# Head preparation in a fused attention and feed-forward kernel: key and value weights stacked in pairs of heads, one transpose for both

## The chip, the cores and the metric

The kernel runs on one core of one Trainium2 chip. The metric is the device time of one execution in microseconds (us), and the time of a kernel is the median of its runs.

## The reference, cut to what matters

The reference takes 128 batches of 32 tokens with 512 features. It mixes the tokens of each batch with a matrix chosen per batch, runs a latent attention with 32 heads on the result, adds it to the input, and then adds a feed-forward layer with per-batch adapters. Only the attention's weights are touched by the change:

```python
q_c = rmsnorm(hidden @ w_qa, g_qa)                  # 192 latent columns
q   = (q_c @ w_qb)                                  # per head: 128 plain + 64 rotary columns
kv  = hidden @ w_kva                                # 64 latent + 64 rotary columns
k_c = rmsnorm(kv[..., :64], g_kva)
kst = (k_c @ w_kvb)                                 # per head: 128 key columns, 128 value columns
...
out = softmax(q @ k.T * 192**-0.5) @ v
return out_of_all_heads @ w_o
```

The kernel never forms keys and values per head. It folds weights instead: for each head, the plain query weights (192 x 128) times the transposed key weights (128 x 64) give one 192 x 64 matrix, and the value weights (64 x 128) times the head's rows of `w_o` (128 x 512) give one 64 x 512 matrix. Both products need the head's 64 x 128 key and value weights turned, so that the 128 columns lie on the partitions.

## The kernel before, in words

Three functions follow one another: `prepare` (the first 170 us or so of the span), `attend`, and `feed_forward`. The change lies in `prepare` alone.

`prepare` runs 16 steps, each over 256 tokens (two tiles of 128). A step mixes and projects its tokens, and beside that it folds the weights of two heads; 32 heads take 16 steps. Four heads form a group, so a group is loaded every second step, and the even steps (j = 0, 2) scale a new group while the odd steps (j = 1, 3) don't. Steps come in rounds of four that are written out (`step(n, j)`), the first round outside the loop and the other three inside it. Each engine runs its own list of these steps, and semaphores tie the lists together.

TensorE (the function at L263) goes through a step in this order:

- `mix_tile` for both tiles (L269), into the two PSUM tiles `turn_ps[0]` and `turn_ps[1]`;
- `fold` of the two heads turned in the step before: key products (L321, L322), then value products (L326);
- `turn_tokens` of the step before (L292), which waits for the scaled projection `z` from ScalarE (L437);
- `turn_head` of the first head (L307 to L311), `project` of the first tile (L281 to L283, twelve matmuls), `turn_head` of the second head, `project` of the second tile.

`turn_head` reuses the two `turn_ps` tiles, so it waits until the low part of that tile has been taken by VectorE (`y_lo_done`, L492). It issues four transposes per head. Two turn the 128-row query tiles `q0` and `q1` (L307, L308). Two turn the 64-row key and value blocks, with a 64 x 64 corner of the identity (L310, L311):

```python
one = ident[KVR * gp:KVR * (gp + 1), KVR * gp:KVR * (gp + 1)]
pe.transpose(tp[:, 256:320], kv[gp][:, c:c + ND], one)
pe.transpose(tp[:, 320:384], kv[gp][:, c + ND:c + ND + VD], one).then_inc(turned, 1)
```

The tile `kv` is one 128-partition tile: even groups lie in partitions 0 to 63, odd groups in 64 to 127, each with 1,024 columns (four heads of 256). ScalarE copies the 384 columns of a turned head out of PSUM into `head_t[hd]` (`copy_head`, L399), and `fold` reads them one step later.

ScalarE's order in a step (L441): `split_y` of tile 0 (L393), `scale` of the step before (L436, L437), `split_y` of tile 1, `copy_head` of the first head (L399), `copy_turned` (L417, L418), `split_out` (L412), in odd steps `split_fold` (L406 to L408), in even steps `scale_group` (L366, L370), `copy_head` of the second head, `norms` of tile 0 (L424), in even steps `rope_high` (L380, L384), `norms` of tile 1, `roots` (L429). VectorE (L558) does `split_y` (L492), in even steps `scale_group` (L496 on `q1`, L497 on `kv`), the low parts, the key rotation (L540 to L542), the reciprocal norms (L552), and in even steps `rope_lo` (L492).

The queue of SP issues the loads of a group a step ahead of its use (`group`, L168): one DMA for `q0` (L171), two for `q1` (L173), one for `kv` (L175), then the stores of the turned tokens (L193 to L197), the rows of `w_o` (L179) and the tokens of the next step (L185). Each group has one semaphore, `group_in`, to which its four DMAs add 64; ScalarE and VectorE wait for all four (L365, L495).

Of the kernel before, what the change touches and what calls it, by code (L numbers as in the profile page):

```python
# [19 lines left out]
ALU = mybir.AluOpType  # L20
# [3 lines left out]
P = 128  # L24
# [5 lines left out]
NH, QR, KVR, RD, ND, VD = 32, 192, 64, 64, 128, 128  # L30
# [20 lines left out]
def wait_for(eng, sem, count):  # L51

    if not (isinstance(count, int) and count <= 0):
        eng.wait_ge(sem, count)


def prepare(nc, t, w, scratch):
# [10 lines left out]
    QC, KC = 4 * QK, 4 * (ND + VD)  # L68
    FOLD = NH * RD
    with ExitStack() as ctx:  # L70
        sb = lambda name, shape, dt=F32: ctx.enter_context(nc.sbuf_tensor(name, shape, dt))
        ps = lambda name, shape: ctx.enter_context(nc.psum_tensor(name, shape, F32))
        sem = lambda name: ctx.enter_context(nc.semaphore(name))
        ident = sb("ident_p", [P, P])

        q0 = [sb(f"q0{i}", [P, QC]) for i in range(2)]
        q1 = [sb(f"q1{i}", [P, QC]) for i in range(2)]
        kv_both = sb("kv", [P, KC])
        kv = [kv_both[KVR * i:KVR * (i + 1), :] for i in range(2)]
        wo = [sb(f"wo{i}", [P, 4, D]) for i in range(2)]  # L80
        head_t = [sb(f"head_t{i}", [P, 384]) for i in range(2)]
        hi_tmp = sb("hi_tmp", [P, 2, 256], F32R)
        gains = sb("gains", [P, 3])
# [24 lines left out]
        fold_ps = ps("fold_ps", [P, 2, 4, RD])  # L108
        out_ps = ps("out_ps", [P, D])
# [5 lines left out]
        group_in = [sem(f"group_in{i}") for i in range(2)]  # L115
# [6 lines left out]
        turned = sem("turned")  # L122
# [27 lines left out]
        w_qb, w_kvb, w_o = t["L0_attn_w_qb"], t["L0_attn_w_kvb"], t["L0_attn_w_o"]  # L150
# [11 lines left out]
        def heads_of(n, j):  # L162

            return 2 * n + (j - 1) // 2, (j - 1) // 2 % 2, 2 * ((j - 1) % 2)

        @block.sync
        def _(sp):
            def group(g, gp):  # L168
                wait_for(sp, turned, 4 * (g - 1))
                wait_for(sp, rope_done, g - 1)  # L170
                sp.dma_start(q0[gp][:, :], w_qb[0:P, bass.ds(g * QC, QC)]).then_inc(group_in[gp], 16)  # L171
                for half in range(2):
                    sp.dma_start(q1[gp][64 * half:64 * half + 64, :], w_qb[P:QR, bass.ds(g * QC, QC)])\  # L173
                        .then_inc(group_in[gp], 16)
                sp.dma_start(kv[gp], w_kvb[:, bass.ds(g * KC, KC)]).then_inc(group_in[gp], 16)  # L175

            def output_rows(g, gp):
                wait_for(sp, folded, 2 * (g - 1))
# [83 lines left out]
        @block.tensor  # L262
        def _(pe):  # L263
            def mix_tile(i, j, tl):

                pe.wait_ge(mix_built, 2 * i + tl + 1)
                wait_for(pe, turn_copied, 2 * (i - 2) + tl + 1)
                for k in range(KB):
                    mm = pe.matmul(turn_ps[tl][:, k, :], x_in[j % 2][:, tl, k * P:(k + 1) * P], mix[j % 2][:, tl, :],  # L269
                                   start=True, stop=True)  # L270
                mm.then_inc(mixed, 1)

            def project(i, tl):
                m = 2 * i + tl
                pe.wait_ge(y_lo_done, m + 1)
                pe.wait_ge(y_hi_done, m + 1)
                if tl == 0:
                    wait_for(pe, qk_scaled, i)
                    wait_for(pe, kr_rotated, i)
                for k in range(KB):  # L280
                    pe.matmul(a_ps[tl][:, 0:QA], y_hi[tl][:, k, :], wa_hi[:, k, :], start=(k == 0), stop=False)  # L281
                    pe.matmul(a_ps[tl][:, 0:QA], y_hi[tl][:, k, :], wa_lo[:, k, :], start=False, stop=False)
                    mm = pe.matmul(a_ps[tl][:, 0:QA], y_lo[tl][:, k, :], wa_hi[:, k, :], start=False, stop=(k == KB - 1))  # L283
                mm.then_inc(projected, 1)

            def turn_tokens(i):

                pe.wait_ge(qk_scaled, i + 1)
                pe.wait_ge(kr_rotated, i + 1)
                for tl in range(2):  # L290
                    for b, (c, m) in enumerate(FJ):
                        mm = pe.transpose(z_ps[0:m, tl, b, :], z[:, tl, c:c + m], ident[:, :])  # L292
                mm.then_inc(z_turned, 1)

            def turn_head(n, j, hd):

                i = STEPS * n + j
                g, gp, h0 = heads_of(n, j)
                h = h0 + hd
                if h == 0:  # L300
                    pe.wait_ge(q0_scaled, g + 1)
                    pe.wait_ge(qkv_scaled, 2 * (g + 1))
                if not (isinstance(n, int) and n == NS // STEPS):
                    pe.wait_ge(y_lo_done, 2 * i + hd + 1)
                tp = turn_ps[hd][:, :, :].rearrange("p a b -> p (a b)")
                c = h * (ND + VD)
                pe.transpose(tp[:, 0:128], q0[gp][:, h * QK:h * QK + ND], ident[:, :])  # L307
                pe.transpose(tp[:, 128:256], q1[gp][:, h * QK:h * QK + ND], ident[:, :])  # L308
                one = ident[KVR * gp:KVR * (gp + 1), KVR * gp:KVR * (gp + 1)]
                pe.transpose(tp[:, 256:320], kv[gp][:, c:c + ND], one)  # L310
                pe.transpose(tp[:, 320:384], kv[gp][:, c + ND:c + ND + VD], one).then_inc(turned, 1)  # L311

            def fold(n, j):
                i = STEPS * n + j
                g, gp, h0 = heads_of(n, j)
                if h0 == 0:
                    wait_for(pe, nope_done, g)
                    pe.wait_ge(wo_in[gp], 16 * (n + (j - 1) // 4 + 1))
                for hd in range(2):
                    pe.wait_ge(turn_copied, 2 * (i - 1) + hd + 1)  # L320
                    pe.matmul(fold_ps[:, 0, h0 + hd, :], head_t[hd][:, 0:128], head_t[hd][:, 256:320], start=True, stop=True)  # L321
                    pe.matmul(fold_ps[:, 1, h0 + hd, :], head_t[hd][:, 128:256], head_t[hd][:, 256:320],  # L322
                              start=True, stop=True)
                wait_for(pe, out_lo, i - 1)
                for hd in range(2):
                    mm = pe.matmul(out_ps[64 * hd:64 * hd + 64, :], head_t[hd][:, 320:384], wo[gp][:, h0 + hd, :],  # L326
                                   start=True, stop=True)
                mm.then_inc(folded, 1)

            def step(n, j):  # L330
                i = STEPS * n + j
                first = isinstance(n, int) and j == 0
                pe.wait_ge(x_loaded[j % 2], 16 * (2 * n + j // 2 + 1))
                mix_tile(i, j, 0)
                mix_tile(i, j, 1)
                if not isinstance(n, int) or j >= 2:
                    fold(n if j else n - 1, (j - 1) % STEPS)
                if first:
                    pe.wait_ge(wa_hi_done, 1)
                    pe.wait_ge(wa_lo_done, 1)  # L340
                    project(i, 0)
                    project(i, 1)
                    pe.wait_ge(tab_in, 32)
                else:
                    turn_tokens(i - 1)
                    turn_head(n, j, 0)
                    project(i, 0)
                    turn_head(n, j, 1)
                    project(i, 1)

            run(pe, step)
            fold(NS // STEPS - 1, STEPS - 1)
            turn_head(NS // STEPS, 0, 0)
            turn_head(NS // STEPS, 0, 1)
            turn_tokens(NS - 1)
            fold(NS // STEPS, 0)

        @block.scalar
        def _(act):
# [2 lines left out]

            def scale_group(g, gp, turns):

                act.wait_ge(group_in[gp], 64 * (turns + 1))  # L365
                nc.scalar.activation(q0[gp][:, :], q0[gp][:, :], ACT.Copy, scale=gscale[:, 0:1]).then_inc(q0_scaled, 1)  # L366
                act.wait_ge(q0_scaled, g + 1)
                qv = q0[gp][:, :].rearrange("r (h c) -> r h c", h=4)
                for x in range(2):
                    nc.scalar.activation(  # L370
                        w["w0_hi"][:, bass.ds(g * 256 + x * P, P)].rearrange("r (h f) -> r h f", h=4),
                        qv[:, :, ND + x * HR:ND + (x + 1) * HR], ACT.Copy)
# [109 lines left out]
        def _(dve):  # L482
# [9 lines left out]
                return nc.vector.tensor_tensor(out, whole, hi.bitcast(F32), ALU.subtract)  # L492

            def scale_group(g, gp, turns):
                dve.wait_ge(group_in[gp], 64 * (turns + 1))  # L495
                nc.vector.tensor_scalar(q1[gp][:, :], q1[gp][:, :], gscale[:, 1:2], None, ALU.mult).then_inc(qkv_scaled, 1)  # L496
                nc.vector.tensor_scalar(kv[gp], kv[gp], gains[KVR * gp:KVR * (gp + 1), 2:3], None, ALU.mult)\  # L497
                    .then_inc(qkv_scaled, 1)

            def rope_lo(g, gp):  # L500
# [1042 lines left out]
```

## Time and profile before

| what | value |
|---|---|
| median of 3 runs | 1174.69 us (1172.80 to 1177.21) |
| the profiled execution, its own time | 1177.66 us |
| its span | 1175.5 us |
| mean granted TensorE clock | 0.975 of full speed |

The trace comes from the one profiled execution. PE is TensorE's matrix unit, PEld its weight load, DVE VectorE, ACT ScalarE, POOL GpSimd; SPq is the queue on which SP issues DMAs. In a timeline each row gives the start in us, the duration in us, engine, line, operation, tile written <- tiles read, shapes, how many instructions the row merges, and in square brackets the idle time just before it with what ended that idle time. The starts of matmuls are recorded; their ends are modelled, and they overlap, so the cost of a matmul in a stream is read as the distance to the next start.

### The profile page before, as it was taken

To read this page: it belongs to the slowest core of one execution; us is meant where nothing else is said; L and a number is where in the kernel's file an instruction comes from. 1 tells how busy PE (TensorE), PEld (TensorE's weight loads), DVE (VectorE), ACT (ScalarE), POOL (GpSimd) and SP (SyncE) were. 2 spreads that over 40 slices of the span, in tenths; PEclk is the share of its full clock that TensorE was granted. 3 is DMA by queue.
4 is the path that set the end of the run, shared out by engine and by line. 5 is a ranking of instruction groups with operands and counts; after the bars stand their busy time and mean duration, and the time that the engine had idled before them with its cause. 6 is when DMAs were issued, how large, how long until landed. Compare 5 with 4: busy or idle time off the path is not lost. (4 is left out here: it accounts for less than half of the span.)

```text
span 1175.5 us, 24712 instructions
## 1 busy us (share of the span) xinstructions
PE 1117.3 (95%) x8128; PEld 911.2 (78%) x8128; DVE 676.7 (58%) x1029; ACT 434.9 (37%) x866; POOL 264.2 (22%) x400
## 2 busy tenths in 40 slices
PE   5999986899999999999999999999999985799998
PEld 5888875787888888887888888887888863577776
DVE  2455545565766667666676676765766547333332
ACT  4777763332333324333333323333333313122221
POOL 3111102222222222322232222322232202122210
PEclk9999998899999999999999999999999996899999
DMA  7676721323213232232322322323223216144443
GB/s 206 201 212 215 219 79 50 81 64 93 81 49 98 62 91 80 58 99 54 91 80 65 99 57 81 88 66 100 71 57 97 57 49 164 50 141 135 138 146 108
DMA packets 89624, 118.40 MB, mean 101 GB/s; under 512 B 26731, under 2 KB 42738, under 8 KB 89462
## 3 DMA queue, kind: packets, MB, share of 16 engines
q1 hardware_dynamic: 80054, 101.33, 30.6%
q10 hardware_dynamic: 9536, 16.65, 4.6%
q8 instruction: 17, 0.28, 0.1%
q14 instruction: 17, 0.14, 0.0%
HBM read 60.25 MB, written 24.12 MB: 72 GB/s over the span
## 5 line engine op out<-in xcount | busy, mean ns | idle before, releaser
L921 POOL TENSOR_TENSOR rot<-rot_a,rot_b 128x512 f32<-128x512 f32 x128 | 192.8, 1517 | 599.2 <-DVE rot_b L951 599.2
L814 PE MATMUL o_ps<-n_hi,c_hi 128*128 128x512 f32 x512 | 210.0, 410 | 2.5 <-DVE c_lo L991 2.5
L816 PE MATMUL o_ps<-n_hi,c_lo 128*128 128x512 f32 x512 | 203.8, 398 | 0.0
L815 PE MATMUL o_ps<-n_lo,c_hi 128*128 128x512 f32 x512 | 203.6, 398 | 0.0
L991 DVE TENSOR_TENSOR c_lo<-bank,c_hi 128x1024 fp32r<-128x1024 f32 x64 | 78.4, 1225 | 157.0 <-ACT c_hi L886 157.0
L762 PE MATMUL bank<-q_split,w_hi 128*128 128x256 f32 x512 | 145.7, 285 | 2.9 <-PEq L70 2.9
L763 PE MATMUL bank<-q_split,w_lo 128*128 128x256 f32 x512 | 145.6, 284 | 0.0
L764 PE MATMUL bank<-q_split,w_hi 128*128 128x256 f32 x512 | 145.5, 284 | 0.0
L766 PE MATMUL bank<-q_split,w 128*128 128x256 f32 x512 | 145.4, 284 | 0.0
L765 PE MATMUL bank<-q_split,w 128*128 128x256 f32 x512 | 145.4, 284 | 0.0
L814 PEld LDWEIGHTS o_ps<-n_hi,c_hi 128*128 128x128 f32 x512 | 97.3, 190 | 46.5 <-issue 27.6
L890 ACT ACTIVATE soft<-soft 128x1024 f32<-128x1024 f32 x32 | 34.0, 1061 | 248.8 <-DVE soft L967 248.8
L871 ACT ACTIVATE heads<-bank 64x512 f32<-64x512 f32 x128 | 75.7, 591 | 134.6 <-PE bank L766 134.5
L886 ACT ACTIVATE c_hi<-bank 128x1024 fp32r<-128x1024 f32 x64 | 65.6, 1025 | 141.2 <-PE bank L799 77.2
L816 PEld LDWEIGHTS o_ps<-n_hi,c_lo 128*128 128x128 f32 x512 | 97.3, 190 | 23.1
L815 PEld LDWEIGHTS o_ps<-n_lo,c_hi 128*128 128x128 f32 x512 | 97.2, 190 | 19.2
L762 PEld LDWEIGHTS bank<-q_split,w_hi 128*128 128x128 f32 x512 | 98.7, 193 | 6.0 <-issue 4.6
L763 PEld LDWEIGHTS bank<-q_split,w_lo 128*128 128x128 f32 x512 | 98.8, 193 | 1.4
L764 PEld LDWEIGHTS bank<-q_split,w_hi 128*128 128x128 f32 x512 | 98.9, 193 | 0.0
L765 PEld LDWEIGHTS bank<-q_split,w 128*128 128x128 f32 x512 | 98.8, 193 | 0.0
L766 PEld LDWEIGHTS bank<-q_split,w 128*128 128x128 f32 x512 | 98.7, 193 | 0.0
L951 DVE TENSOR_TENSOR rot_a<-bank,tab 128x512 f32<-128x512 f32 x128 | 85.9, 671 | 21.3 <-PE bank L766 21.0
(156 smaller groups left out, 1882.4 us busy)
## 6 DMA issues: line engine op xcount, KB each, us to landing
heads<-rot SPq DMA_DIRECT2D x512, 64.0 KB, 2.0
x_in<-in_x SPq DMA_DIRECT2D x16, 512.0 KB, 6.0
wo<-in_L_attn_w_o SPq DMA_DIRECT2D x8, 1024.0 KB, 5.5
x_res<-in_x SPq DMA_DIRECT2D x16, 512.0 KB, 4.1
s_x<-x_out SPq DMA_DIRECT2D x16, 512.0 KB, 3.2
out<-y ACTq DMA_DIRECT2D x32, 256.0 KB, 3.2
x<-s_x ACTq DMA_DIRECT2D x28, 256.0 KB, 3.1
b_rows<-s_lora_bf SPq DMA_DIRECT2D x100, 32.0 KB, 2.1
```

The costliest lines, as they stand in the source:

```text
L762: pe.matmul(out, w["w0_hi"][:, cols], q_split[:, 0, :], start=True, stop=False)
L763: pe.matmul(out, w["w0_lo"][:, cols], q_split[:, 0, :], start=False, stop=False)
L764: pe.matmul(out, w["w0_hi"][:, cols], q_split[:, 1, :], start=False, stop=False)
L765: pe.matmul(out, w["w1"][:, cols], q_split[:, 2, :], start=False, stop=False)
L766: mm = pe.matmul(out, w["w1"][:, cols], q_split[:, 3, :], start=False, stop=True)
L814: pe.matmul(o_ps[:, tl, :], c_hi[:, j, toks], w["n_hi"][:, n, :], start=(n == 0), stop=False)
L815: pe.matmul(o_ps[:, tl, :], c_hi[:, j, toks], w["n_lo"][:, n, :], start=False, stop=False)
L816: mm = pe.matmul(o_ps[:, tl, :], c_lo[:, j, toks], w["n_hi"][:, n, :], start=False, stop=(n == 15))
L871: nc.scalar.activation(heads[0:64, 0:4:2, g, :], source[0:64, :, :], ACT.Copy)
L921: nc.gpsimd.tensor_tensor(rot[:, :, g, :], rot_a[g % 2][:, :, :], rot_b[g % 2][:, :, :], ALU.add).then_inc(rope_added, 1)
L951: ins = nc.vector.tensor_tensor(dst[:, :, :].rearrange("p x (b s) -> p x b s", s=S), src.unsqueeze(1).to_broadcast(both), tab[:, m, :, :]. ...
L991: nc.vector.tensor_tensor(view(c_lo), weighed[:, :, tl, :, :], view(c_hi).bitcast(F32), ALU.subtract).then_inc(c_lo_done, 1)
```

## The change

The key and value weights of two neighbouring heads are loaded one below the other, the first head of the pair in partitions 0 to 63 and the second in 64 to 127. The tile is now `[128, 2, 256]` per group, one for even and one for odd groups: two pairs of heads with 256 columns. The first `turn_head` of a step turns the 128 x 128 block that holds the keys of both heads, the second the one that holds the values of both, so each issues three transposes of 128 rows instead of four. `fold` takes keys from `head_t[0]` and values from `head_t[1]`. A group's `kv` load is now two DMAs of half the size, whose source rows are runs of 256 numbers instead of 1,024, and the group's semaphore counts to 80. VectorE scales 128 partitions x 512 columns instead of 64 x 1,024.

```diff
-        kv_both = sb("kv", [P, KC])
-        kv = [kv_both[KVR * i:KVR * (i + 1), :] for i in range(2)]
+        kv = [sb(f"kv{i}", [P, 2, ND + VD]) for i in range(2)]
...
-                sp.dma_start(kv[gp], w_kvb[:, bass.ds(g * KC, KC)]).then_inc(group_in[gp], 16)
+                heads = w_kvb[:, bass.ds(g * KC, KC)].rearrange("r (pr hd c) -> hd r pr c", pr=2, hd=2)
+                for hd in range(2):
+                    sp.dma_start(kv[gp][KVR * hd:KVR * (hd + 1), :, :], heads[hd]).then_inc(group_in[gp], 16)
...
-                c = h * (ND + VD)
                 pe.transpose(tp[:, 0:128], q0[gp][:, h * QK:h * QK + ND], ident[:, :])
                 pe.transpose(tp[:, 128:256], q1[gp][:, h * QK:h * QK + ND], ident[:, :])
-                one = ident[KVR * gp:KVR * (gp + 1), KVR * gp:KVR * (gp + 1)]
-                pe.transpose(tp[:, 256:320], kv[gp][:, c:c + ND], one)
-                pe.transpose(tp[:, 320:384], kv[gp][:, c + ND:c + ND + VD], one).then_inc(turned, 1)
+                pe.transpose(tp[:, 256:384], kv[gp][:, h0 // 2, hd * ND:hd * ND + ND], ident[:, :]).then_inc(turned, 1)
...
-                    pe.matmul(fold_ps[:, 0, h0 + hd, :], head_t[hd][:, 0:128], head_t[hd][:, 256:320], start=True, stop=True)
...
+                    keys_t = head_t[0][:, 256 + KVR * hd:256 + KVR * (hd + 1)]
+                    pe.matmul(fold_ps[:, 0, h0 + hd, :], head_t[hd][:, 0:128], keys_t, start=True, stop=True)
...
-                    mm = pe.matmul(out_ps[64 * hd:64 * hd + 64, :], head_t[hd][:, 320:384], wo[gp][:, h0 + hd, :],
-                                   start=True, stop=True)
+                    values_t = head_t[1][:, 256 + KVR * hd:256 + KVR * (hd + 1)]
+                    mm = pe.matmul(out_ps[64 * hd:64 * hd + 64, :], values_t, wo[gp][:, h0 + hd, :], start=True, stop=True)
...
-                act.wait_ge(group_in[gp], 64 * (turns + 1))
+                act.wait_ge(group_in[gp], 80 * (turns + 1))
...
-                dve.wait_ge(group_in[gp], 64 * (turns + 1))
+                dve.wait_ge(group_in[gp], 80 * (turns + 1))
                 nc.vector.tensor_scalar(q1[gp][:, :], q1[gp][:, :], gscale[:, 1:2], None, ALU.mult).then_inc(qkv_scaled, 1)
-                nc.vector.tensor_scalar(kv[gp], kv[gp], gains[KVR * gp:KVR * (gp + 1), 2:3], None, ALU.mult)\
+                nc.vector.tensor_scalar(kv[gp][:, :, :], kv[gp][:, :, :], gains[:, 2:3], None, ALU.mult)\
```

## Rows read from the trace of the kernel before

**Rows 1.** The page: busy time of TensorE over the span.
```profile
PE 1117.3 (95%) x8128; PEld 911.2 (78%) x8128; DVE 676.7 (58%) x1029; ACT 434.9 (37%) x866; POOL 264.2 (22%) x400
```

**Rows 2.** Busy us by engine, first and last of 13 steps; end: clock, DMA share, GB/s.
```profile
30.98:40.31 9.33, 9.33 (x69) 7.97 (x67) 4.41 (x14) 7.21 (x25) 1.72 (x8) 1.00 0.62 203
...
142.79:152.10 9.31, 9.31 (x68) 7.96 (x67) 4.39 (x13) 7.11 (x25) 0.00 (x0) 1.00 0.64 211
```

**Rows 3.** Timeline of PE: one turned head and the first projection matmuls behind it.
```profile
82.00 0.27 PE L307 MATMUL turn_ps<-ident_p,q 128*128 128x128 f32 x1
82.11 0.27 PE L308 MATMUL turn_ps<-ident_p,q 128*128 128x128 f32 x1
82.31 0.27 PE L310 MATMUL turn_ps<-ident_p,kv 64*128 64x64 f32 x1
82.42 0.22 PE L311 MATMUL turn_ps<-ident_p,kv 64*128 64x64 f32 x1
82.58 0.41 PE L281 MATMUL a_ps<-wa_hi,q_split 128*128 128x320 f32 x1
82.83 0.30 PE L282 MATMUL a_ps<-wa_lo,q_split 128*128 128x320 f32 x1
82.97 0.31 PE L283 MATMUL a_ps<-wa_hi,q_split 128*128 128x320 f32 x1
```

**Rows 4.** Timeline of PE in the feed-forward: four 128-row transposes, then matmuls.
```profile
1081.13 0.63 PE L1322 MATMUL xt_ps<-ident_f,x 128*128 128x128 f32 x4
...
1081.84 0.39 PE L1348 MATMUL f_ps<-fc_lo,xt_hi 128*128 128x512 f32 x1
1082.07 0.39 PE L1349 MATMUL f_ps<-fc_hi,xt_lo 128*128 128x512 f32 x1
```

**Rows 5.** Timeline: ScalarE from an odd step's last project to the next token turn.
```profile
87.07 0.33 ACT L424 ACTIVATE wa_raw<-a_ps 128x192 f32<-128x192 f32 x1 [0.71 <-PE a_ps L283]
...
89.55 0.33 ACT L437 ACTIVATE z<-a_ps,inv 128x64 f32<-128x64 f32 x1
...
90.60 0.87 PE L292 MATMUL z_ps<-ident_p,z 128*128 128x128 f32 x6
```

**Rows 6.** Timeline: ScalarE from an even step's first copied head to the next token turn.
```profile
73.36 0.49 ACT L399 ACTIVATE head_t<-turn_ps 128x384 f32<-128x384 f32 x1 [1.61 <-PE turn_ps L311]
...
78.35 0.33 ACT L424 ACTIVATE wa_raw<-a_ps 128x192 f32<-128x192 f32 x1
...
80.84 0.32 ACT L437 ACTIVATE z<-a_ps,inv 128x64 f32<-128x64 f32 x1
...
81.28 0.64 PEld L292 LDWEIGHTS z_ps<-ident_p,z 128*128 128x128 f32 x6 [0.81 <-ACT z L437]
```

**Rows 7.** Timeline of DVE in the same stretch: the low part of tile 0.
```profile
81.08 0.69 DVE L492 TENSOR_TENSOR q_split<-turn_ps,q_split 128x512 fp32r<-128x512 f32 x1
```

**Rows 8.** Timeline of the SP queue: a group's `kv` load, the next store behind it.
```profile
80.45 0.47 SPq L175 DMA_DIRECT2D kv<-in_L_attn_w_kvb  x1
84.11 0.42 SPq L193 DMA_DIRECT2D s_kc<-z  x1
```

**Rows 9.** DMA issues, 0 to 200 us: count, KB each, median us from issue to landing.
```profile
kv<-in_L_attn_w_kvb SPq DMA_DIRECT2D x8, 256.0 KB, 5.5
s_q_t<-zt SPq DMA_DIRECT2D x16, 128.0 KB, 1.8
```

**Rows 10.** Timeline of DVE: the same group's first use, and the scaling of `kv`.
```profile
91.01 0.61 DVE L496 TENSOR_SCALAR q<-q,gscale 128x768 f32<-128x768 f32 x1
91.54 0.74 DVE L497 TENSOR_SCALAR kv<-kv,gains 64x1024 f32<-64x1024 f32 x1
```

**Rows 11.** Timeline of the SP queue at the start: the first `kv` load.
```profile
10.65 0.60 SPq L175 DMA_DIRECT2D kv<-in_L_attn_w_kvb  x1
```

**Rows 12.** Timeline of ACT at the start: the first group, and the second norms behind it.
```profile
16.06 0.94 ACT L366 ACTIVATE q<-q,gscale 128x768 f32<-128x768 f32 x1 [0.97 <-DMA kv<-in_L_attn_w_kvb]
...
19.82 0.33 ACT L424 ACTIVATE wa_raw<-a_ps 128x192 f32<-128x192 f32 x1 [0.59 <-PE a_ps L283]
```

More of the change, by code:

```diff
@@ L320, in fold @@
                     pe.wait_ge(turn_copied, 2 * (i - 1) + hd + 1)
-                    pe.matmul(fold_ps[:, 0, h0 + hd, :], head_t[hd][:, 0:128], head_t[hd][:, 256:320], start=True, stop=True)
-                    pe.matmul(fold_ps[:, 1, h0 + hd, :], head_t[hd][:, 128:256], head_t[hd][:, 256:320],
-                              start=True, stop=True)
+                    keys_t = head_t[0][:, 256 + KVR * hd:256 + KVR * (hd + 1)]
+                    pe.matmul(fold_ps[:, 0, h0 + hd, :], head_t[hd][:, 0:128], keys_t, start=True, stop=True)
+                    pe.matmul(fold_ps[:, 1, h0 + hd, :], head_t[hd][:, 128:256], keys_t, start=True, stop=True)
                 wait_for(pe, out_lo, i - 1)
                 for hd in range(2):
-                    mm = pe.matmul(out_ps[64 * hd:64 * hd + 64, :], head_t[hd][:, 320:384], wo[gp][:, h0 + hd, :],
-                                   start=True, stop=True)
+                    values_t = head_t[1][:, 256 + KVR * hd:256 + KVR * (hd + 1)]
+                    mm = pe.matmul(out_ps[64 * hd:64 * hd + 64, :], values_t, wo[gp][:, h0 + hd, :], start=True, stop=True)
                 mm.then_inc(folded, 1)
```

## The prediction

> **What bounds the kernel now.** I read the page first: PE is busy for 95% of the span, so TensorE's order of work is the place to look [rows 1]. Busy time is no proof, as the ends of matmuls are modelled, so I then cut the preparation into its steps. Thirteen successive steps show the same picture, first and last alike: PE busy from end to end, at a granted clock of 1.00, with a step every 9.3 us, while ACT has 7.2 us of work [rows 2]. The reader is to see that odd and even steps take the same time although an even step gives ACT and DVE a group to scale; a period that doesn't move with their load belongs to PE.
>
> Within a step I read the timeline of PE by distances between starts [rows 3]. L307 to L308 is 0.11 us, but L308 to L310, where the 64-row blocks begin, is 0.20. L310 to L311 is 0.11 again, although it moves only 64 columns. L311 to the first projection matmul is 0.16, and from there to the second 0.25, where the third follows after 0.14. A whole head, L307 to L282, takes 0.83 us. So the two key and value transposes cost more than their two slots: one dear change on the way in, one on the way out.
>
> Last I followed what ends ACT's chain, since a faster PE may meet it. After an odd step z is ready at 89.55 + 0.33 = 89.88 and PE takes it at 90.60, 0.72 later; before that ACT sat idle 0.71 for PE [rows 5]. After an even step z is ready at 81.16 and taken at 81.28, only 0.12 later; and from the copy of the first head at 73.36 to that point ACT's norms start with no idle time ahead of them [rows 6]. In even steps ACT and PE are all but tied.
>
> **The change part by part.** *TensorE.* Per head one transpose goes and the 64-row form goes with it. Lower bound: the slot alone, 0.11, plus the 0.09 by which the entry is dear (0.20 against 0.11), 0.20 in all. Upper bound: every slot ideal, 3 x 0.11 + 0.14 = 0.47 against 0.83, so 0.36. Nearest row for the value between: in the feed-forward, four 128-row transposes go straight over into 128-row matmuls [rows 4]. From the first transpose to the second matmul is 0.71; less one matmul slot of 0.23, that is 0.48 for four transposes and the change of kind, 0.37 for three. With one projection slot of 0.14 the new head would take 0.51. I take 0.83 - 0.51 = 0.32 per head.
>
> The Trainium skill ("TensorEngine Tiling (Array Packing)", Tiling Modes) says that changing the tiling mode, not merely the tile, drains TensorE. The trace agrees at the entry (0.20 against 0.11); by the rule the way back is a drain as well, which speaks for the sum at 0.32 (6.8 us) over the one at 0.20 (4.9 us).
>
> *Odd steps, eight of them (1, 3 ... 15).* Two heads save 0.64. ACT's end follows PE's last projection at a fixed distance here, and its 0.71 of idle time shrinks only to 0.71 - 0.64 + 0.15 = 0.22, so PE still sets the step: 8 x 0.64 = 5.1 us.
>
> *Even steps, seven of them (2, 4 ... 14).* PE would save 0.64 too, but ACT's unbroken chain begins when the first head is turned. That end comes earlier by less than 0.32: the last transpose now starts 0.22 after L307 and lasts about 0.27 like L308, ending at 0.49, where L311 ended at 0.42 + 0.22 = 0.64 [rows 3]. So ACT starts 0.15 earlier and ends 0.15 earlier. Of the 0.12 between z and PE some is the way of the signal; I take half, 0.06, as free. An even step gains 0.21, 1.5 us over seven, and the rest turns into some 0.4 us in which PE waits for z. What is late next is DVE: its low part of tile 0 ends at 81.77 [rows 7], and the turned head behind it starts at 82.00 [rows 3]; it moves forward by the same 0.15 with the chain, so it just keeps up.
>
> *After the loop* two more heads are turned, 0.64 on PE, again just behind a wait for z. Between 0 and 0.64 I take the even step's rate, 0.2.
>
> *Copies and folds.* Columns, operands' sizes and waits stay; only which half of which tile is read changes. Zero; nothing covers that, and nothing needs to.
>
> *VectorE.* The multiply of `kv` took 0.74 for 64 x 1,024 [rows 10]; at half the columns it takes between nothing and that. In the even step it lies ahead of work that waits for ACT, so either end costs zero; without that cover it could give back at most 0.74 per group.
>
> *Loads.* Each group has one more DMA on SP's queue. Issuing one takes 0.47, from 80.45; two end near 81.4, and the store queued behind starts only at 84.11, as it waits for ACT [rows 8]. Queued behind the larger semaphore count are, on ACT, the second head's copy and the norms, and on DVE the key rotation; PE waits for both. The group of 80.45 was landing 5.5 us after issue [rows 9], at 86, and first used at 91.01 [rows 10]: 5 us of cover. The shorter runs, 1 KB each, are no stranger: the 128 KB store of the turned tokens has them too, and lands in 1.8 us [rows 9]. The first group has no such cover: ACT waited 0.97 for it [rows 12]. One more issue there costs up to 0.60 [rows 11], and ACT's next idle time on that chain is 0.59, ahead of its second norms [rows 12]. Between 0 and 0.6 lost, I take 0, since the cover is as large as the delay.
>
> *Sum:* 5.1 + 1.5 + 0.2 = 6.8 us. The profiled execution of 1177.66 would come to 1170.9; it stands 3 us above the median, and from the median of 1174.69 I get 1167.9. With 0.20 per head the sum is 8 x 0.40 + 1.5 + 0.2 = 4.9, with 0.36 it is 5.8 + 1.5 + 0.2 = 7.4: the forecast's own range is 1167.3 to 1169.8. One measurement of this kernel can tell about 0.5%, 5.9 us, from no change, so the forecast lies just beyond that line.
>
> **The rivals.** *PE sets even steps too.* If ACT's chain has slack that starts and ends don't show, all 32 heads count: 32 x 0.32 = 10.2 us, 1164.5. For it: every step takes 9.3 whatever ACT's load [rows 2]. Against it: 0.12 [rows 6]. Chance 0.12.
>
> *The switch stays.* If the dear gaps belong to the change between number formats or tiles of another kind, and not to the 64 rows, a head saves only its slot of 0.11: 8 x 0.22, even steps 7 x 0.12 (the turned head ends 0.06 earlier, plus the free 0.06), 0.1 at the end, 2.7 us, 1172.0. Then the change doesn't do half of what it seems to. Against it: transposes and split matmuls meet without it in the feed-forward [rows 4]. Chance 0.08.
>
> *The first group waits for two loads in a row.* If the second half lands a whole small transfer later, 1.8 us [rows 9], the start loses 1.8 - 0.6 = 1.2 once: 1169.1. Against it: loads issued together run side by side. Chance 0.06. The Trainium skill ("DMA: Bandwidth & Descriptors", Anatomy of one DMA — SWDGE (gpsimd) path) puts a fixed part of about 2.0 us into every DMA; added up in full that is, as an estimate, 1.4 lost and 1169.3, and no row here shows such adding up.
>
> *Slower: every group arrives late.* If splitting rows into 1 KB runs slows the loads, the wait at L365 and L495 takes the place of PE's bound in the even steps. It decides from the point where landing takes over 10.5 us (80.45 to 91.01) in place of 5.5. With 13 us, six groups in the loop lose 2.5 each, 15 us, against 6.8 gained: about 1183. Against it: DMA share of 0.62 to 0.64 in a step [rows 2], and the 1.8 us above. Chance 0.04.
>
> **How the numbers follow.** The forecast has 0.70, and the rivals 0.12, 0.08, 0.06 and 0.04. The predicted time is the forecast's 1167.9. The range reaches down to the first rival, 1164.5, and up to 1171.0, past the late first group and the bounds of the per-head price; the unmoved switch and the slow loads stay outside, 0.12 with a little for scatter of the median. Faster by over 0.5% means below 1168.8: about two thirds of the forecast (0.48) and the first rival (0.12), 0.60. Within 0.5%: the rest of the forecast (0.22), the switch and the first group, 0.36. Slower: 0.04.
>
> **What would show each step.** The page counts 32 matmuls fewer. In PE's timeline L307, L308 and one 128-row transpose follow at 0.11, and a head to the second projection matmul takes 0.51. Odd steps take 8.7 us and even steps 9.1, with PE waiting for z after even steps only. The `kv` loads land well ahead of use. Equal short steps would speak for the first rival, a gap of 0.20 ahead of the new transpose for the second, ACT or DVE idle on `kv` in the loop for the slow loads. A saving given back in `attend`, or steps that stay at 9.3, would make the prediction wrong.

## The result and the profile after

The kernel before took 1174.69 us in the median (1172.6 to 1177.21, 5 executions), the changed one 1170.59 us (1168.99 to 1174.88, 5 executions). The ratio is 0.9964, with a 95% interval of 0.9948 to 0.9979. So the change saves 4.1 us, 0.36%, where the sum had said 6.8.

Two rows of the page of the changed kernel answer to [rows 1]. TensorE issues 32 matmuls fewer, as forecast:

```profile
span 1169.7 us, 24668 instructions
...
PE 1103.9 (94%) x8096; PEld 904.3 (77%) x8096; DVE 676.0 (58%) x1029; ACT 435.4 (37%) x866; POOL 263.1 (22%) x400
```

The windows of three successive steps of the changed kernel, cut from one token turn to the next (columns as in [rows 2]): an odd step, an even one, an odd one.

```profile
41.49:50.19 8.70, 8.70 (x64) 7.72 (x65) 4.93 (x17) 7.14 (x24) 1.62 (x8) 1.00 0.62 159
50.19:59.30 9.11, 8.68 (x66) 7.73 (x64) 4.61 (x19) 7.54 (x27) 2.13 (x9) 1.00 0.83 282
59.30:68.02 8.72, 8.70 (x65) 7.71 (x65) 4.75 (x16) 6.72 (x24) 1.64 (x8) 1.00 0.66 156
```

Before, every step lasted 9.3 and PE was busy from end to end. Now PE has 8.7 us of work in each, but the even step lasts 9.11, so that PE stands for 0.43 in it. Its timeline shows where (the head answers to [rows 3], the last row is the turn after the even step):

```profile
50.19 0.87 PE L293 MATMUL z_ps<-ident_p,z 128*128 128x128 f32 x6
50.90 0.27 PE L307 MATMUL turn_ps<-ident_p,q 128*128 128x128 f32 x1
51.01 0.27 PE L308 MATMUL turn_ps<-ident_p,q 128*128 128x128 f32 x1
51.12 0.27 PE L309 MATMUL turn_ps<-ident_p,kv 128*128 128x128 f32 x1
51.15 0.39 PE L282 MATMUL a_ps<-wa_hi,q_split 128*128 128x320 f32 x1
51.38 0.31 PE L283 MATMUL a_ps<-wa_lo,q_split 128*128 128x320 f32 x1
...
59.30 0.87 PE L293 MATMUL z_ps<-ident_p,z 128*128 128x128 f32 x6 [0.43 <-ACT z L435]
```

Three transposes follow each other at 0.11, the projection comes 0.03 behind the last, and from L307 to the second projection matmul it is 51.38 - 50.90 = 0.48, before 0.83. The idle time in the last row is that of an even step and names ScalarE's `z`. ScalarE's chain in that step answers to [rows 6]:

```profile
51.43 0.49 ACT L397 ACTIVATE head_t<-turn_ps 128x384 f32<-128x384 f32 x1 [1.40 <-PE turn_ps L309]
...
56.44 0.33 ACT L422 ACTIVATE wa_raw<-a_ps 128x192 f32<-128x192 f32 x1
...
58.93 0.32 ACT L435 ACTIVATE z<-a_ps,inv 128x64 f32<-128x64 f32 x1
```

From the copied head at 51.43 to the end of `z` at 59.25 it is 7.82, as it was in [rows 6] (73.36 to 81.16, 7.80): ScalarE does what it did, and now TensorE waits for it.

The loads stay ahead of use. At the start of the changed kernel SP issues two DMAs in place of one, ScalarE's first scaling begins 0.14 later than in [rows 12] (its wait reads 2.60 for 0.97 because it began 1.5 earlier), and its second norms follow without the 0.59 of idle time they had:

```profile
10.86 1.31 SPq L176 DMA_DIRECT2D kv<-in_L_attn_w_kvb  x2
...
16.20 0.94 ACT L364 ACTIVATE q<-q,gscale 128x768 f32<-128x768 f32 x1 [2.60 <-DMA kv<-in_L_attn_w_kvb]
...
19.13 0.33 ACT L422 ACTIVATE wa_raw<-a_ps 128x192 f32<-128x192 f32 x1
```

So the steps of the preparation did what was forecast, and yet the end came 4.1 us earlier and not 6.8. Where the rest went is the question of most of the experiments.

### The profile page after: what moved, and what is told of

The parts are those of the page before. It is cut to its first block and busy times, and to the rows that moved or that the text cites. A ratio compares the mean times of both kernels' runs of the same rounds, so it can differ in the third digit from the quotient of the medians.

```text
span 1169.7 us, 24668 instructions
## 1 busy us (share of the span) xinstructions
PE 1103.9 (94%) x8096; PEld 904.3 (77%) x8096; DVE 676.0 (58%) x1029; ACT 435.4 (37%) x866; POOL 263.1 (22%) x400
## 5 line engine op out<-in xcount | busy, mean ns | idle before, releaser
L760 PE MATMUL bank<-q_split,w_hi 128*128 128x256 f32 x512 | 145.7, 285 | 2.9 <-PEq L70 2.9
L762 PE MATMUL bank<-q_split,w_hi 128*128 128x256 f32 x512 | 145.4, 284 | 0.0
L760 PEld LDWEIGHTS bank<-q_split,w_hi 128*128 128x128 f32 x512 | 98.7, 193 | 6.0 <-issue 4.6
L762 PEld LDWEIGHTS bank<-q_split,w_hi 128*128 128x128 f32 x512 | 98.7, 193 | 0.0
```

The costliest lines, as they stand in the source:

```text
L760: pe.matmul(out, w["w0_hi"][:, cols], q_split[:, 0, :], start=True, stop=False)
L762: pe.matmul(out, w["w0_hi"][:, cols], q_split[:, 1, :], start=False, stop=False)
```

## The experiments

Differences between kernels are given with one standard error of the means of all their executions. All timed executions of the kernel before together, 66 of them, have a mean of 1175.36; the 18 of the changed kernel have 1171.2, so over all it saves 4.2 +- 0.5.

**The changed kernel again**, unchanged, for a closer interval.

> The changed kernel once more. All theories: odd steps 8.64 us, even steps 9.11, first query matmul 7 to 9 us earlier than before. In the first profile the stretch from the first query matmul to the first transpose of the feed-forward was 845.3 us against 842.5 before, so 2.8 us of what the preparation saved was gone by then. Theory A, the shift itself costs that (a systematic give-back): 845 again, and a ratio near 0.9964 again. Theory B, that stretch scatters from execution to execution by some us whatever the kernel: it lies anywhere in 842 to 846, and the ratio may come out anywhere in 0.993 to 0.998.

Measured: 1171.65 (12 executions) beside 1175.64 of the kernel before; ratio 0.997, interval 0.9959 to 0.9981, which is 2.2 to 4.8 us. Even steps 9.10 (the first 8.93), odd ones 8.62 to 8.69. The steps save what they should and the whole stays short of 6.8.

**The loads alone.** Stacked weights, two DMAs and the shorter scaling as in the change, but each head turned by four transposes, two of them of 64 rows (and `fold` reads each head's own tile again, which is left out here):

```
-  pe.transpose(tp[:, 256:384], kv[gp][:, h0 // 2, hd * ND:hd * ND + ND], ident[:, :])
+  half = slice(KVR * hd, KVR * (hd + 1))
+  pe.transpose(tp[:, 256:320], kv[gp][half, h0 // 2, 0:ND], ident[half, half])
+  pe.transpose(tp[:, 320:384], kv[gp][half, h0 // 2, ND:ND + VD], ident[half, half])
```

> Stacked loads and the 128-partition scaling kept, but four transposes per head as before, two of them over 64 rows. Theory A (TensorE's order of work is all of it): a head takes 0.83 us from its first transpose to the second projection matmul, steps stay at 9.31, ratio 1.000 within 0.002. Rival (the loads or VectorE's shorter scaling carry part of the gain or cost something): steps or the start move by more than 0.1 us each, ratio off by 0.002 or more.

Measured: 1177.01, ratio 1.001 (0.9998 to 1.0023); steps 9.32 to 9.33. VectorE's scaling of `kv` takes 0.48 for 128 x 512 where it took 0.74 [rows 10], and nothing comes of it. Loads and scaling bring no gain; at most they cost a little at the start (the mean is 1.0 +- 0.6 above the kernel before). All of the gain is TensorE's.

**A fourth transpose.** The changed kernel with one more 128-row transpose per head, into columns that nobody reads. It parts the two halves of the saving: the slot comes back, the 64-row form doesn't.

```
+  pe.transpose(tp[:, 384:512], kv[gp][:, h0 // 2, hd * ND:hd * ND + ND], ident[:, :])
```

> The changed kernel with a fourth transpose per head, a second one of the same 128-row block into unused columns. Theory A (leaving the 64-row form is worth about 0.24 of the 0.35 per head): the head takes 0.48 + 0.11 = 0.59 us to the second projection matmul, odd steps 8.64 + 0.22 = 8.86, even steps 9.11 + 0.11 = 9.22, ratio near 0.997. Rival (the count of transposes is what matters): 0.83 again, steps 9.3, ratio 1.000.

Measured: 1170.64, ratio 0.9966 (0.9955 to 0.9977). Odd steps 8.84 to 8.92, even ones 9.20 to 9.22 (the first 9.03). PE's timeline of one head:

```profile
78.90 0.27 PE L308 MATMUL turn_ps<-ident_p,q 128*128 128x128 f32 x1
79.01 0.27 PE L309 MATMUL turn_ps<-ident_p,kv 128*128 128x128 f32 x1
79.12 0.27 PE L310 MATMUL turn_ps<-ident_p,kv 128*128 128x128 f32 x1
79.15 0.39 PE L282 MATMUL a_ps<-wa_hi,q_split 128*128 128x320 f32 x1
```

Four transposes at 0.11 each, with no gap of 0.20 among them and 0.03 from the last to the projection, where it was 0.16 in [rows 3]. The odd step says the same: (9.31 - 8.87) / 2 = 0.22 per head for leaving the 64-row form, and (8.87 - 8.68) / 2 = 0.10 for the slot. The Trainium skill ("TensorEngine Tiling (Array Packing)", Tiling Modes) says that a change of tiling mode drains TensorE. The trace agrees, on the way in (0.20, now 0.11) and on the way out (0.16, now 0.03): two thirds of the saving come from leaving the 64-row form. One thing here was not expected: this kernel's preparation is longer than the changed kernel's by 2.4 us (below), and its time is the same.

**ScalarE relieved.** The changed kernel, with two of ScalarE's copies of an even step (the rotary rows of the second query part into `w1`) given to VectorE:

```
-  nc.scalar.activation(w["w1"][0:64, ...], qv[0:64, ...], ACT.Copy)
+  dve.wait_ge(qkv_scaled, 2 * g + 1)
+  nc.vector.tensor_copy(w["w1"][0:64, ...], qv[0:64, ...])
```

> The changed kernel with two of ScalarE's four rotary copies of an even step moved to VectorE, behind its scaling of the group; ScalarE's chain in even steps is 0.5 us shorter. Theory A (ScalarE holds the even steps): even steps fall from 9.11 to about 8.64 like the odd ones, TensorE no longer waits for z, 7 x 0.47 = 3.3 us more saved, ratio about 0.003 below that of the changed kernel in the same job. Rival (VectorE or the loads hold them): even steps stay at 9.0 to 9.2, or grow as VectorE has more to do.

Measured: 1168.47 (6 executions), ratio 0.9949 (0.9937 to 0.9961), the fastest of all. Even steps fall from 9.10 to 8.74, so ScalarE did hold them. Odd ones now take 8.6 to 9.0, and one of them 9.64. In the waits of this kernel from 20 to 160 us (us in total, times, longest) ScalarE waits for a store, and TensorE, behind odd steps, for ScalarE's `z`:

```profile
ACT z L430 <- DMA s_k_t<-zt: 2.8, 3, 1.3
...
PE z_ps L293 <- ACT z L431: 1.9, 3, 1.1
```

ScalarE may not write the next `z` until the last tokens are stored. The wait is not new with this kernel. The changed kernel has it too, in its first trace with

```profile
ACT z L434 <- DMA s_k_t<-zt: 1.5, 3, 0.8
```

and in its third, below, it makes one odd step longer; the kernel before has none in either of its traces. So the store is the next bound, nearly as close behind as ScalarE was. Against the changed kernel in the same job the saving is 2.6 +- 0.8 us where 3.3 was expected, and at the first query matmul only 0.9 of it is there (below): the odd steps gave back most of what the even ones gained. Where the rest of the 2.6 comes from was not followed.

**The preparation by itself.** Both kernels with all that follows the preparation left out: no attention and no feed-forward; `x` is copied to the output.

> The kernel before with everything behind its preparation left out (attention and feed-forward); the input is copied to the output instead, one large transfer behind the preparation. Taken with prep_after: the difference of their medians is what the change saves in the preparation itself, free of the scatter of the rest. Its ratio to the whole kernel before means nothing.

> The changed kernel cut in the same way. Theory A (the preparation saves what its steps show, eight odd steps at 0.68 and seven even ones at 0.21 and 0.3 at the end): 7.2 us less than prep_before, and the rest of the kernel then gives back some 3 us. Theory B (the start or the end of the preparation scatter or give back part): 4 us less than prep_before, as in the whole kernel. The scatter of single executions says more: within 1 us in both cuts, the scatter of the whole kernel lies behind the preparation; 3 us or more, inside it.

Measured: 198.18 and 191.60, 5 executions each: 6.6 us of medians, 6.3 +- 0.5 of means. The preparation saves what the sum said.

**Up to the end of attention.** Both kernels without the feed-forward; the rows behind attention are copied to the output.

> The kernel before without its feed-forward: preparation and attention run in full, then the attention's rows are copied to the output in one large transfer. Taken with attn_after: the cut preparations differed by 6.6 us, the whole kernels by 3.5 to 4.1. Theory A (the attention gives back): the two cuts differ by about 4 us. Theory B (it is given back behind the attention, where the feed-forward's weights are prepared): they differ by about 6.6 us. Its ratio to the whole kernel before means nothing.

> The changed kernel cut in the same way: 4 us below attn_before by theory A, 6.6 us below it by theory B; scatter of 1 us in both cuts would put the whole kernel's scatter of 5 us behind the attention, 4 us or more inside it.

Measured: 1002.11 and 995.08: 7.0 of medians, 6.4 +- 1.0 of means. Taken by its times this says that nothing is lost in attention. With that error it can't tell a loss of 1 or 2 us from none, and its own traces, below, show one.

**The kernels as they are, once more**, for their traces.

> The kernel before, for one more trace. Steps of 9.31 us. The stretch from the first query matmul to the first transpose of the feed-forward: 842 to 844 if what follows the preparation takes the same in both kernels, 839 to 841 if the changed kernel's shift gives back some 3 us there (it showed 845.3 and 841.2).

> The changed kernel, for one more trace. Steps of 8.64 and 9.11 us; the same stretch anywhere in 841 to 846 if it scatters whatever the kernel.

Measured: 1175.35 and 1168.56, one execution each: here all 6.8 us arrive, though 0.9 of them fall behind VectorE's 61st of the 64 subtractions `c_lo` of attention, where the granted clock differs (below). What is given back varies from execution to execution.

The changed kernel's trace also has one odd step of 9.37 us, among others of 8.64 to 8.70:

```profile
44.49 2.01 SPq L196 DMA_DIRECT2D s_q_t<-zt  x1
...
49.28 0.42 ACT L434 ACTIVATE z<-a_ps,inv 128x192 f32<-128x192 f32 x1 [1.43 <-DMA s_k_t<-zt]
...
50.47 0.87 PE L293 MATMUL z_ps<-ident_p,z 128*128 128x128 f32 x6 [0.61 <-ACT z L435]
```

The issue of one store takes 2.01 where the same issue a step later takes 0.37; ScalarE then waits 1.43 for the store behind it, and TensorE 0.61 for ScalarE. Two more kernels have this long step, ScalarE relieved (9.64, an issue of 1.91) and the next experiment's changed kernel (9.30, an issue of 1.95).

**VectorE's meeting with GpSimd.** In the preparation of the feed-forward's weights VectorE stands still while GpSimd subtracts 128 x 2,048 elements. In the profiled execution of the changed kernel the stall fell on a longer spot, 5.17 us for a pair of instructions that takes 0.85 elsewhere:

```profile
972.74 5.17 DVE L1138 TENSOR_SCALAR w_int<-packed 64x512 int32<-64x512 int32 x2
...
973.08 4.54 POOL L1197 TENSOR_TENSOR w_lo<-w_raw,w_hi 128x2048 fp32r<-128x2048 f32 x1 [6.16 <-ACT w_hi L1172]
```

So I moved that subtraction to VectorE, behind its third block, in both kernels:

```
-  pool.wait_ge(w_hi_done, 1)
-  nc.gpsimd.tensor_tensor(w_lo[:, :, :], w_raw[:, :, :], w_hi[:, :, :].bitcast(F32), ALU.subtract)...
+  if j == 2:
+      dve.wait_ge(w_hi_done, 1)
+      nc.vector.tensor_tensor(w_lo[:, :, :], w_raw[:, :, :], w_hi[:, :, :].bitcast(F32), ALU.subtract)...
```

> The kernel before, with one move in the preparation of the feed-forward's weights: the low half of w (128x2048 subtraction) is computed on VectorE after its third dequantized block instead of on GpSimd, where it takes 4.5 to 4.8 us and VectorE stands still for 2.7 to 4.3 us beside it. Both theories: VectorE's stall of about 3 us goes and an instruction of about 2.2 us comes, so the kernel stays within 1.5 us of the kernel before (1173 to 1176). This run is the partner of the next one.

> The kernel after, with the same move of the low half of w from GpSimd to VectorE. Theory A (the saving is given back where VectorE meets GpSimd's subtraction in the preparation of the feed-forward's weights, because the length of the stall hangs on which instruction meets it): with the meeting gone the whole saving of the preparation reaches the end, 6.0 to 7.0 us less than its partner. Theory B (it is given back by TensorE's granted clock, or by scatter behind attention that has nothing to do with that meeting): the difference to the partner stays at the 3.9 +- 0.5 us of the two kernels as they are.

Measured: 1176.46 (12 executions) and 1169.99 (5): 6.5 of medians, but 4.9 +- 0.7 of means, which lies between the theories. The stall is gone, as the changed kernel's VectorE shows, with 2.28 us in place of GpSimd's 4.5:

```profile
978.55 2.28 DVE L1150 TENSOR_TENSOR w_lo<-w_raw,w_hi 128x2048 fp32r<-128x2048 f32 x1
...
980.76 0.85 DVE L1138 TENSOR_SCALAR w_int<-packed 64x512 int32<-64x512 int32 x2
```

With the meeting gone the difference of the means grows from 4.17 to 4.93, by 0.8 +- 0.9: theory A may hold a part, but no share of it is shown. The trace of the second kernel points elsewhere: measured from the first query matmul, it enters this stage 3.1 us later than its partner. Of these, 1.6 are lost up to VectorE's 19th subtraction `c_lo` of attention. Another 1.4 are lost over the last three of the 64, and there the granted clock differs (first its partner, then this kernel; columns as in [rows 2]):

```profile
934.79:957.30 22.51, 19.09 (x126) 13.88 (x125) 12.01 (x11) 4.14 (x4) 0.00 (x0) 0.92 0.29 80
930.53:954.43 23.90, 20.46 (x126) 14.54 (x125) 12.01 (x11) 4.14 (x4) 0.00 (x0) 0.86 0.28 78
```

The same 126 matmuls stand in both. In the second TensorE waits 3.39 us for `probs`, and the matmuls behind that wait start 0.43 apart at first and later 0.23: the lower of the clock's two levels, 1.2 GHz, and then the upper, 2.4 GHz. In the first trace of the changed kernel the same stretch has a clock of 1.00 and takes 20.98.

## Where the saving goes: code loads beside the issues of the rotated queries, and the clock

I therefore laid all traces side by side from the first query matmul (L762 before, L760 after). From the 19th `c_lo` on they keep the same pace for long: over the next 42 of these subtractions the profiled executions of before and after take 506.22 and 506.20 us, and the others 506.1 to 506.2 but for ScalarE relieved with 505.6. Up to the 19th they differ. In those first units TensorE waits with its scores (`s_ps`) for the rotated queries, which SP carries into `heads` by 16 DMAs in a row. The waits of TensorE at its scores in the 152 us that begin 38 us behind the first query matmul, in the kernel before:

```profile
PE s_ps L782 <- DMA heads<-rot: 1.8, 2, 1.2
```

and in the changed kernel:

```profile
PE s_ps L780 <- DMA heads<-rot: 2.4, 3, 1.7
PE s_ps L780 <- issue: 2.1, 2, 1.1
```

1.8 us have become 4.5. The SP queue shows why. Four rows of 16 issues each begin some 34, 58, 83 and 107 us behind the first query matmul. The first of them in the kernel before:

```profile
203.97 10.05 SPq L681 DMA_DIRECT2D heads<-rot  x16
```

in the changed kernel, the first and the third:

```profile
195.41 11.29 SPq L679 DMA_DIRECT2D heads<-rot  x16
...
245.06 11.28 SPq L679 DMA_DIRECT2D heads<-rot  x16
```

and in the kernel with the fourth transpose:

```profile
197.74 10.04 SPq L680 DMA_DIRECT2D heads<-rot  x16
```

The DMA view of the changed kernel over that first row of issues (the GB/s of 40 equal slices, then the queues) shows what comes between:

```profile
GB/s 0 0 0 0 189 44 116 116 58 174 7 210 15 247 29 109 109 0 7 7 15 0 196 36 138 95 80 153 44 174 15 203 29 152 80 87 145 51 174 7
...
q1 hardware_dynamic: 672, 0.92, 33.3%
q8 instruction: 1, 0.02, 0.8%
```

and of the kernel before:

```profile
GB/s 0 0 0 0 57 187 17 147 114 49 187 25 130 131 33 204 25 130 131 24 212 25 122 139 25 204 33 114 147 0 220 41 98 163 0 220 41 90 171 0
...
q1 hardware_dynamic: 672, 0.92, 37.2%
```

The same 672 packets, but in the changed kernel one packet of a queue of instructions lies in this stretch, and next to no data moves for five slices of 0.28 us (0, 7, 7, 15, 0). That goes with the 1.25 us by which SP's issues end late. For all traces, in us from the first query matmul: the moments, from 10 to 100 us, at which q8 starts to bring code (whole us, cut off), the lengths of SP's first and third row of issues, and the sum of TensorE's waits at its scores:

```
kernel                          q8 loads            rows of issues   s_ps waits
before                          29 49 67 82 96      10.05  10.04     1.8
before, once more               29 49 71 81 96      10.05  10.04     1.3
loads alone                     30 50 72 82 97      10.04  10.04     1.1
subtraction on VectorE, before  30 49 68 83 97      10.04  10.04     1.6
without feed-forward, before    30 50 71 82 97      10.04  10.05     1.2
fourth transpose                29 48 70 81 95      10.04  10.04     1.8
after                           37 53 71 87         11.29  11.28     4.5
after, again                    36 52 71 87         11.12  10.86     3.6
after, third                    40 52 71 87         10.90  10.37     2.2
ScalarE relieved                40 52 71 87         10.51  10.56     1.9
subtraction on VectorE, after   41 52 72 87         10.51  11.38     3.3
without feed-forward, after     38 53 72 88         11.08  10.65     2.8
```

In the upper six no load starts inside either row, and all twelve rows take 10.04 or 10.05. (The load at 81 to 83 starts 0.4 to 0.7 ahead of the third row and still runs during its first issue; it delays nothing there.) In the lower six one starts inside each, and all twelve take 10.37 to 11.38. Within each of these twelve rows one issue alone is long: it takes 0.95 to 1.97 from its start to the next, where the others take 0.63, and it starts between 0.2 ahead of the load and 0.4 behind it.

The other rows fit, with two additions. In the fourth row of the upper six a load starts, at 112 to 114, and there too one issue beside it takes 1.17 to 1.58. The second row has one issue of 0.96 or 0.97 in all twelve traces, beside no load of q8; a load of the other instruction queue, q14, follows 1.6 to 2.0 behind it, in one kernel only after the row's end. And a row that lies ahead of these four, at 8 to 9, takes 10.10 or 10.11, so 10.04 is not the length of every row that meets no load. The preparation shows the same as the twelve rows: the long issue of 2.01 at 44.49 in the third trace lies beside a load of q8 that starts at 44.55, those of 1.91 and 1.95 beside loads at 44.95 and 44.98.

The fourth transpose is the control: it differs from the changed kernel in TensorE's program alone, has as many transposes as the kernel before, and stands with it. So 32 transposes fewer move the loads from 29 or 30 to between 36 and 41, and from 81 to 83 to 87 or 88, out of gaps and into two rows of issues. I read q8 as TensorE's own code from this, as only TensorE's program differs between those two.

What it costs, in us: the first table column is the gain at the first query matmul, the second that at the 19th `c_lo`, the third that of the whole kernel over 1175.36. The first two are taken against the means, 168.2 and 427.9, of three traces of the old program (the kernel before once more, the subtraction on VectorE, and without feed-forward); the first profile is left out, as its first step took 10.89 where these took 9.35 to 9.41.

```
kernel                    at the query   at the 19th c_lo   whole kernel
loads alone                   -1.0            -1.1           -1.0 +- 0.6
fourth transpose               3.8             4.7            4.3 +- 0.5
after (mean of three)          6.2             5.0            4.2 +- 0.5
ScalarE relieved               7.1             7.4            6.6 +- 0.6
```

The changed kernel loses 1.2 of its 6.2 between the two points, and the fourth transpose none, which fits a time that is no worse with 2.4 us more of preparation. From the first query matmul to the 19th `c_lo` the lower six traces take 259.4 to 262.3 us and the upper six 258.8 to 260.2, in the mean 1.3 +- 0.5 more. What a load costs varies: in ScalarE relieved and in the third trace of the changed kernel the two rows were late by 1.0 and 1.2 together and nothing was lost; in the first trace of the changed kernel they were late by 2.5, and it took 2.5 more than the mean of the three old traces.

What is left, 0.8 between 5.0 and 4.2, lies within the errors. The granted clock of every execution is on record, and it is where single executions part: in the 61 of the kernel before that have one, and in the 18 of the changed kernel, the long ones have the lower clock (correlation -0.84 in both). As an estimate, a span times one minus its mean clock is the time lost to the lower level: 27.8 +- 0.2 us before and 28.6 +- 0.5 after. The 0.9 +- 0.6 between them would be the 0.8 that is left; whether the change brings it about or chance does can't be told from 18 executions. The three traced executions of the changed kernel are faster than its mean, 1169.4 against 1171.2. Apart from that, VectorE's meeting with GpSimd cost more in two traces: TensorE's wait for `bt_lo` there is 6.2 us in the first trace of the changed kernel and 6.4 in ScalarE relieved, against 4.5 before.

That the code load and SP's delay go together is shown in 24 rows of issues out of 24, and by the one long issue beside each load. That the one causes the other is argued: the fourth transpose moves the load and the delay together by TensorE's program alone, but what holds SP's issue is not seen, and a third cause that moves with both is not ruled out. A kernel that shifts TensorE's code by a few instructions on purpose, and does nothing else, would test it; this was not tried.

## Why the prediction was right or wrong

**Per head: right, slightly small.** The forecast was 0.83 to 0.51, 0.32 saved. It is 0.48, 0.35 saved, just under the upper bound of 0.36. The neighbour taken from the feed-forward [rows 4] was the right one, and the lower bound, which left the way back dear, was refuted by the fourth transpose. With it falls the rival in which the switch stays.

**Odd steps: right, but for one store.** Forecast 8.7, measured 8.62 to 8.71 in the first two traces of the changed kernel, with no idle time of PE. The third has one step of 9.37, in which ScalarE waits for a store, whose issue lies beside a code load, and PE for ScalarE. The prediction asked of the stores only when they start, not by when they have to be done.

**Even steps: right.** Forecast 9.1 with some 0.4 of waiting for `z`; measured 9.10 and 0.43 (the first of the seven 8.93), and ScalarE relieved brought 8.74. The rival in which PE sets even steps too is refuted.

**The ends of the loop: sizes off, in both directions.** From the 15th token turn to the 16th it is 7.77 for 8.79. This stretch holds the last odd step and also the two heads that are turned behind the loop, which TensorE turns ahead of its 16th token turn: 1.0 saved where 0.64 + 0.2 was forecast. The start was costed at nothing, with 0.6 as its bound. In five traces of the old loads the first turn came at 22.9 to 23.8, in nine of the new ones at 23.1 to 24.0: 0.5 later in the mean, so the nearer value was the bound. That is less than the 1.2 of the rival with two loads in a row. The sum of the preparation, 6.8, holds all the same against the measured 6.6, in part because the loss at the start and the small gains over the forecast cancel.

**VectorE and the loads: right.** Nothing gained, and in the loop nothing late: the halves land in 4.5 us, the whole took 5.5 [rows 9].

**From the preparation to the end: wrong.** The sum took each us saved before attention as a us saved at the end, and the text named a saving given back in `attend` as what would make it wrong. That happened: of 6.2 us at the first query matmul 5.0 are left after nine units of attention, most likely through code loads that meet SP's issues, and 4.2 at the end, where the granted clock may be the rest. No view of the kernel before that I read speaks of this, as there the loads fall beside those rows; but the code loads stand in the DMA view, and that they would move when TensorE's program gets shorter could have been asked. The measured 1170.59 lies inside the range, close to its upper end, by luck: that end had been set for the first group and the per-head bounds, and no term of it stands for a saving that is given back.

## What to carry to other kernels

Distances between starts on TensorE find what busy time hides: a row of transposes of 64 rows inside 128-row work cost a dear change on the way in and one on the way out, and stacking two operands so that one full transpose serves both took away more than the slot. When a bound is removed, look for the engine that is nearly tied with it (here ScalarE in every second step) before the gain is multiplied by the number of steps. And follow a saving to the next stage before it is called a gain: cut the kernel off behind each stage and lay the traces side by side from the stage's first instruction, since a shorter program also moves the moments at which its code is brought in.

## What the runs showed of the hardware

Of the rows of 16 DMA issues on SP, the twelve first and third ones without a load of q8 took 10.04 or 10.05, and the twelve with one 10.37 to 11.38, by one issue of 0.95 to 1.97 in place of 0.63 beside the load, with next to no data moved for some 1.3 us in the one that was looked at closely. A 128 x 128 transpose follows another every 0.11 us and goes over to a 128-row matmul in 0.03, but to or from 64-row transposes it costs 0.20 and 0.16. A VectorE instruction that meets GpSimd's subtraction of 128 x 2,048 elements (4.5 us) stands for most of it: a pair of instructions that takes 0.85 took 5.17. The 126 matmuls between VectorE's 61st and 64th `c_lo` took 20.98 us at a granted clock of 1.00, 22.51 at 0.92 and 23.90 at 0.86.
